# Shared experts' third product: fourteen tiles of 128 tokens in place of sixteen of 112

## The chip, the cores and the metric

One core of a Trainium2 chip runs the whole program. The metric is device time in microseconds, the median over executions. Beside it stands one profiled execution, whose trace gives every row below. TensorE is PE, VectorE DVE, ScalarE ACT, GpSimd POOL, SyncE SP.

## The reference

Two layers act on `x` (16 batches of 112 tokens, width 256): each adds a cross-attention on a context of 375 rows and then a feed-forward part. The change lies in the feed-forward part of the first layer, a mixture of experts. Two shared experts see every token:

```python
def _swiglu_stacked(x, w1, b1, w2, b2, w3, b3):
    p1 = jnp.einsum('btd,ndh->nbth', x, w1) + b1[:, None, None, :]
    p2 = jnp.einsum('btd,ndh->nbth', x, w2) + b2[:, None, None, :]
    glu = jax.nn.silu(p1) * p2
    return jnp.einsum('nbth,nhd->nbtd', glu, w3) + b3[:, None, None, :]
...
shared = _swiglu_stacked(x, sw1, sb1, sw2, sb2, sw3, sb3).mean(axis=0)
return shared + routed
```

`routed` is the weighted sum of two out of eight routed experts for each token. Everything is float32, the hidden width is 512, so the third product contracts over 2 x 512 for both shared experts at once.

## The kernel before

The program is written by hand for the five engines, each with its own ordered list of instructions; semaphores order them against each other. The sixteen batches are worked in four groups of four (`G = 4`, `GS = 448` tokens). The loop over `i` of each engine takes the attention of group `i` and, woven into it, the feed-forward part of group `i - 1`; also woven in are keys and values for the second layer (`keys`, `values`). After the loop the last group's feed-forward part runs by itself, then 35 tiles of the routed experts, then the second layer.

For one group of the shared experts:

- `up(i, m)` on PE (L1087), for eight blocks `m` of the hidden width: two products into two PSUM banks, 448 tokens as moving columns. It waits for `glu_ready` of an earlier block, since the banks come round again.
- `silus(i, m)` on ACT (L897) takes the first bank, `glu(i, m)` on DVE (L511) multiplies it with the second into `gluT[:, m, :]`, hidden on the partitions, tokens along the free axis.
- `down(i, j)` on PE (L1102), for each of the four batches `j`: eight products accumulate in one bank; the 112 tokens of the batch are the stationary columns, 256 columns of `sw3` the moving ones. In the trace each of these float32 products is two records.
- `shared_out(i, j)` on DVE (L518) adds the bank to `x_res`, the running residual, 112 tokens on the partitions. It signals `sh_read`, which frees the bank for `down(i, j + 2)` and for the next group's `up`.

What stands around it in PE's order is written out by hand. For `i = 1` (group 0): `keys(5)`, `down(0, 0)`, `down(0, 1)`, `values(5)`, `down(0, 2)`, `keys(6)`, the turning of group 2's inputs, `down(0, 3)` in two halves with `values(6)` between, `keys(7)`, `inputs_in(2)`, `values(7)`. For `i = 3` (group 2): `keys(13)` and `down(2, 0)`, then after the loop `hidden_over(3)` (L999, transposes of group 3's normalized rows), `down(2, 1)`, `gated(3)`, `keys(14)`, `down(2, 2)`, `positions(3)`, `down(2, 3)`, `up(3, 0)`, `keys(15)`, `up(3, 1)` to `up(3, 7)`, `down(3, 0)` to `down(3, 3)`, with the first transposes of the routed experts' rows (L1435) before and in the last.

On DVE the last stretch reads: `slotted(3)` (places of the tokens in the routed experts' rows), `keys(14)`, `shared_out(2, 2)`, `shared_out(2, 3)`, `rows_behind`, `tiles_counted`, `glu(3, 0)`, `keys(15)`, `glu(3, 1)`, `segments_begun` and `experts_of_tiles`, `glu(3, 2)`, `rows_of_tiles`, `glu(3, 3)` and on, bookkeeping between the glus. `keys(b)` is three DVE instructions (L524, L528, L530) that split keys into three bfloat16 parts; they need ACT's eviction (L903), and PE's next keys need the first of them (`k_read`).

POOL adds biases to `x_res` (L331), raises variances to the power -1/2 (L324, L326), and scatters the tokens' rows to the routed experts by indirect DMA (L355, and rows of zeros, L393). SP loads weights (L276) and, when all is scattered, the experts' rows (L1332). ACT copies the chosen expert's weights in the routed part (L1406).

Of the kernel before, what the change touches and what calls it, by code (L numbers as in the profile page):

```python
# [11 lines left out]
ALU = mybir.AluOpType  # L12
# [21 lines left out]
NTILE = DONE[-1]  # L34
SEG = NG * E

NV = 10
# [27 lines left out]
def first_layer(nc, ctx, stages, then, dram, x_res, xh_moe, weight1, weight2, slots, expert_row, row_base, weights, mhalf, ps, bank, ident, ones, tiles_ready, scattered, new_semaphore, pool_semaphore, block):  # L65
# [5 lines left out]
    def sem(name):  # L71
# [15 lines left out]
    cb = sb("cb", [S, 1])  # L87
    bo_row = sb("bo_row", [1, D])
    bo_b = sb("bo_b", [S, D])
# [19 lines left out]
    x1T = sb("x1T", [P, C, GS])  # L109
    silu = sb("silu", [P, 2, GS])  # L110

    iota = sb("iota", [S, E])
# [23 lines left out]
    ntile = sb("ntile", [S, NG, E])  # L136
    prod = sb("prod", [S, NG, E, E])
    before_e = sb("before_e", [S, NG, E])
# [22 lines left out]
        "s_ps", "s_read", "keep_ready", "kept", "max_ready", "p_ready", "pT_ps", "pT_ready", "u_ps", "uT_ready", "o_ps", "o_read",  # L161
        "l_ps", "l_read", "p12_ps", "silu_ready", "glu_ready", "sh_ps", "sh_read", "sb3_added", "beta_added",
        "k_ps", "k1_ready", "k_read", "k2_ready", "k3_ready", "v_ps", "v_ready", "va_ready",
# [16 lines left out]
    def down_in(i, j):  # L180

        return (4 if i == NG - 1 else 0) + j % 2

    def values_in(b):
# [114 lines left out]
    def _(pool):  # L299
# [58 lines left out]
        for i in range(NG):  # L358
            if i + 1 < NG:
                mask((i + 1) * G)  # L360
                if i == 0:
                    power("x", 1)
                for j in range(1, G):
                    mask((i + 1) * G + j)
                if i:
                    power("x", i + 1)
                    pool.wait_ge(s["slots_ready"], i)
                    add_bias(i - 1)
            else:
                pool.wait_ge(s["slots_ready"], i)  # L370
                add_bias(i - 1)
                scatter(i - 1, range(2))
            power("a", i)
            if i + 1 == NG:
                scatter(i - 1, range(2, G))
            power("h", i)
            if 1 <= i < NG - 1:
                pool.wait_ge(s["sh_read"], (i - 1) * G + 2)
                add_beta(pool, i + 1)
                scatter(i - 1)  # L380
# [18 lines left out]
    def _(v):  # L399
# [105 lines left out]

        def glu(i, m):
            v.wait_ge(s["silu_ready"], i * U + (m + 1))
            if i and m == 0:

                v.wait_ge(s["sh_ps"], i * G)  # L510
            V.scalar_tensor_tensor(gluT[:, m, :], bank[up_in(i, m)[1]][:, 0:GS], sb12[:, 1, m:m + 1], silu[:, m % 2, :],  # L511
                                   ALU.add, ALU.mult).then_inc(s["glu_ready"], 1)

        def shared_out(i, j):
            b = i * G + j
            v.wait_ge(s["sb3_added"], i + 1)
            v.wait_ge(s["sh_ps"], b + 1)
            V.scalar_tensor_tensor(x_res[:, b, :], bank[down_in(i, j)][0:S, 0:D], 1.0 / SE, x_res[:, b, :], ALU.mult, ALU.add).then_inc(s["sh_read"], 1)  # L518

        def keys_read(b):  # L520
# [92 lines left out]
        def tiles_counted():  # L613

            V.memset(upto[:, 0, :], 0.0).then_inc(done, 1)
            v.wait_ge(done, n())
            V.tensor_tensor(over[:], counts[:].rearrange("p g e -> p (g e)").unsqueeze(2).to_broadcast([S, SEG, NT_E]),
                            steps[:].unsqueeze(1).to_broadcast([S, SEG, NT_E]), ALU.is_gt).then_inc(done, 1)
            v.wait_ge(done, n())
            V.tensor_reduce(upto[:, 1:, :].rearrange("p g e -> p (g e)"), over[:], axis=AX_X, op=ALU.add).then_inc(done, 1)  # L620
            v.wait_ge(done, n())
            V.tensor_tensor(ntile[:], upto[:, 1:, :], upto[:, 0:NG, :], ALU.subtract).then_inc(done, 1)
            V.tensor_reduce(before_g[:], upto[:], axis=AX_X, op=ALU.add).then_inc(done, 1)
            n()
            v.wait_ge(done, n())
            V.tensor_tensor(prod[:], lower[:].unsqueeze(1).to_broadcast([S, NG, E, E]),
                            ntile[:].unsqueeze(2).to_broadcast([S, NG, E, E]), ALU.mult).then_inc(done, 1)
            v.wait_ge(done, n())
            V.tensor_reduce(before_e[:], prod[:], axis=AX_X, op=ALU.add).then_inc(done, 1)
# [128 lines left out]
        for i in range(1, NG):  # L758
# [7 lines left out]
            o_out(b)  # L766
            output_stat(b)
            if i == 1:
                keys_read(b)
            glu(i - 1, 0)  # L770
            u_out(b + 1)
# [39 lines left out]
            if i + 1 < NG:  # L811
                input_normalized(i + 1)
                shared_out(i - 1, 0)
                keys(b + 1)
                shared_out(i - 1, 1)
                shared_out(i - 1, 2)
                keys(b + 2)
# [18 lines left out]
        shared_out(i - 1, 2)  # L836
        shared_out(i - 1, 3)
        rows_behind()
        tiles_counted()
        glu(i, 0)  # L840
        keys(15)
# [15 lines left out]
        for j in range(G):  # L857
            shared_out(i, j)
        experts["vector"](v, lambda m: second["vector_beside"](v, n, m))
        second["vector"](v, n)  # L860

    @block.scalar
    def _(a):
        A = nc.scalar.activation
        a.dma_start(wq_t, dram["wq_t"].rearrange("(c p) n -> p c n", p=P)).then_inc(s["qk_in"], 16)
        a.dma_start(cols[:], dram["qkv_bias"]).then_inc(s["bias_in"], 16)
        a.dma_start(bo_row[:], dram["bo"].rearrange("(o n) -> o n", o=1)).then_inc(s["bias_in"], 16)
        a.dma_start(ident[:], dram["identity"]).then_inc(s["ident_in"], 16)
# [70 lines left out]
        for i in range(1, NG):  # L939
# [26 lines left out]
            if i + 1 < NG:  # L966
                keys(b + 1)
                if b + 1 < NV:
                    values(b + 1)
                keys(b + 2)  # L970
                turned_over("x", i + 1, xhT)
                if b + 2 < NV:
                    values(b + 2)
                if b + 3 < NV:
# [12 lines left out]
        for m in range(1, U):  # L987
            silus(NG - 1, m)
        experts["scalar"](a, second["scalar_beside"])
        second["scalar"](a)  # L990

    @block.tensor
    def _(t):
# [73 lines left out]
        def up(i, m, halves=range(2)):  # L1067
            if m == 0 and 0 in halves:
# [3 lines left out]
                else:  # L1072
                    t.wait_ge(s["sh_read"], i * G)
                if i == 0:
                    t.wait_ge(s["v_ready"], G)
            elif m == 1:
# [3 lines left out]
                else:  # L1080
                    t.wait_ge(s["sh_read"], i * G)
            elif m > 1:
# [8 lines left out]
        def down(i, j, blocks=range(U)):  # L1091
            b = i * G + j
            if 0 in blocks:
                if j < 2:
                    t.wait_ge(s["glu_ready"], i * U + (U if i < NG - 1 else U - 1))
                else:
                    t.wait_ge(s["sh_read"], b - 1)
# [72 lines left out]
        for k in range(C):  # L1170
            mm(bank[2][0:S, D:2 * D], rep[:, 1, k, :], wo[:, k, :], start=k == 0, stop=False)
        mm(bank[2][0:S, D:2 * D], ones[0:1, 0:S], bo_row[:], start=False, stop=True).then_inc(s["fold_ps"], 1)
        p_T(0)
# [28 lines left out]
        for i in range(1, NG):  # L1202
# [44 lines left out]
            if i + 1 < NG:  # L1247
                down(i - 1, 1)
                values(b + 1)
                down(i - 1, 2)  # L1250
                keys(b + 2)
                t.wait_ge(s["pos_read"], i)
                inputs_over(i + 1)
                down(i - 1, 3, range(U // 2))
                if b + 2 < NV:
                    values(b + 2)
                down(i - 1, 3, range(U // 2, U))
                if b + 3 < NV:
# [15 lines left out]
        positions(i)  # L1274
        down(i - 1, 3)
        up(i, 0)
# [15 lines left out]
        t.wait_ge(s["rw_in"], 3 * 16 * E)  # L1292
        experts["tensor"](t, second["tensor_beside"], lambda: t.wait_ge(s["sh_read"], B))
        second["tensor"](t)
# [188 lines left out]
def second_layer(nc, tensors, first, routed, dram, out, x_res, weight1, weight2, slots, mhalf, ps, bank, ident, new_semaphore, pool_semaphore):  # L1483
# [473 lines left out]
    def scalar_beside(a, m):  # L1957

        if m == 3:
            a.wait_ge(first["sh_read"], B)  # L1960
            for q in range(2):
# [442 lines left out]
def build_program(nc, dram, outs):  # L2404
    with ExitStack() as ctx, ExitStack() as semaphores:
# [39 lines left out]
        with ExitStack() as lent:  # L2445
# [12 lines left out]
            ("sw1", [P, SE, C, H], F32), ("sw2", [P, SE, C, H], F32), ("xh_moe", [S, B, D], F32), ("sw3", [P, SE, HM, D], F32),  # L2458
            ("gluT", [P, SE * HM, GS], F32)))

# [70 lines left out]
```

## Time and profile before

| | us |
|---|---|
| three runs | 756.74, 758.62, 762.70 |
| median | 758.62 |
| profiled execution | 762.75 |
| span of its trace | 760.9 |
| mean granted PE clock, share of full | 0.987 |

The span is the stretch from the first to the last instruction of the trace; the execution's own time has 1.85 us around it. Stretches below are in us from the span's start. A record marked `xN` stands for N instructions merged. Behind an instruction, in brackets, stands how long its engine had been idle and what released it. A busy engine is not always one that sets the end: the chain of waits is followed back from the last instruction.

### The profile page before, as it was taken

To read this page: it belongs to the slowest core of one execution; us is meant where nothing else is said; L and a number is where in the kernel's file an instruction comes from. 1 tells how busy PE (TensorE), PEld (TensorE's weight loads), DVE (VectorE), ACT (ScalarE), POOL (GpSimd) and SP (SyncE) were. 2 spreads that over 40 slices of the span, in tenths; PEclk is the share of its full clock that TensorE was granted. 3 is DMA by queue.
4 is the path that set the end of the run, shared out by engine and by line. 5 is a ranking of instruction groups with operands and counts; after the bars stand their busy time and mean duration, and the time that the engine had idled before them with its cause. 6 is when DMAs were issued, how large, how long until landed. Compare 5 with 4: busy or idle time off the path is not lost.

```text
span 760.9 us, 15535 instructions
## 1 busy us (share of the span) xinstructions
PE 733.5 (96%) x5784; PEld 562.2 (74%) x5784; DVE 462.3 (61%) x1052; ACT 310.7 (41%) x556; POOL 272.8 (36%) x320
## 2 busy tenths in 40 slices
PE   7998999999999999999999999999998999899996
PEld 4785667765766675699999998988766667677775
DVE  4676573457546578634444555738577878688625
ACT  1323211331133131235555454544245765465571
POOL 4975234252230433502200514223733335205051
PEclk9998999999999999999999999999999999999999
DMA  9799733532341295823353322344887676754101
GB/s 258 212 279 314 203 115 119 171 91 81 119 127 52 95 385 180 299 44 87 112 146 98 114 84 85 127 139 127 244 220 195 163 187 176 189 145 124 28 2 50
DMA packets 73068, 113.87 MB, mean 150 GB/s; under 512 B 14929, under 2 KB 59346, under 8 KB 71074
## 3 DMA queue, kind: packets, MB, share of 16 engines
q1 hardware_dynamic: 60928, 80.17, 36.3%
q10 hardware_dynamic: 5906, 17.03, 8.3%
q0 software_dynamic: 6160, 15.67, 6.6%
q8 instruction: 47, 0.77, 0.4%
q14 instruction: 27, 0.22, 0.1%
HBM read 84.27 MB, written 28.41 MB: 148 GB/s over the span
## 4 chain that ended last, share of the span: by engine, by line
PE 82%; DVE 4%; SPq 3%; DMA 3%; ACT 2%; POOL 2%; issue 2%; another core or an unknown queue 1%; ACTq 0%; DVEq 0%; POOLq 0%
PE ps L1452 15%; PE ps L1087 12%; PE ps L1461 7%; PE ps L1102 7%; PE ps L2175 5%; PE ps L2204 5%; PE ps L2195 4%; PE ps L1121 4%; PE ps L1133 3%; PE ps L2168 2%; PE ps L1057 2%; PE ps L1029 2%; PE ps L2149 2%; SPq L208 2%; PE ps L2104 2%
## 5 line engine op out<-in xcount | busy, mean ns | idle before, releaser
L1825 DVE TENSOR_REDUCE mxh<-ps 112x2 f32<-112x750 f32 x128 | 115.3, 933 | 36.1 <-PE ps L2175 33.0
L1452 PE MATMUL ps<-rowsT,w 128*128 128x128 f32 x1120 | 130.8, 275 | 0.0
L1452 PEld LDWEIGHTS ps<-rowsT,w 128*128 128x128 f32 x1120 | 128.0, 192 | 0.1
L2025 ACT ACTIVATE d_pT<-ps 125x448 f32<-125x448 f32 x192 | 92.1, 548 | 49.1 <-PE ps L2195 41.9
L1087 PE MATMUL ps<-x1T,sw 128*128 128x448 f32 x256 | 101.4, 540 | 0.0
L1406 ACT ACTIVATE w<-rw 128x1024 f32 x70 | 73.8, 1056 | 63.5 <-PE ps L1452 56.0
L1087 PEld LDWEIGHTS ps<-x1T,sw 128*128 128x128 f32 x256 | 47.7, 191 | 38.8 <-issue 35.9
L1345 POOL DMA_DIRECT2D yscr<-y x35 | 19.8, 565 | 154.8 <-DVE y L1379 154.8
L1461 PE MATMUL ps<-rw,h 128*128 x280 | 66.4, 380 | 0.0
L2175 PE MATMUL ps<-kst,qst 96*112 96x375 bf16 x256 | 59.4, 337 | 3.5 <-ACT d_xhT L1944 1.9
L897 ACT ACTIVATE silu<-ps,sb 128x448 f32<-128x448 f32 x32 | 20.3, 634 | 96.9 <-PE ps L1087 88.9
L1102 PE MATMUL ps<-sw,gluT 128*112 128x256 f32 x256 | 57.8, 379 | 0.0
L2195 PE MATMUL ps<-qst,kst 128*128 128x112 bf16 x768 | 53.9, 216 | 2.8 <-ACT d_pT L2025 1.8
L1461 PEld LDWEIGHTS ps<-rw,h 128*128 128x128 f32 x280 | 50.7, 190 | 6.8 <-issue 1.4
L2195 PEld LDWEIGHTS ps<-qst,kst 128*128 128x128 bf16 x768 | 43.7, 99 | 15.0 <-issue 6.1
L1102 PEld LDWEIGHTS ps<-sw,gluT 128*112 128x112 f32 x256 | 44.8, 177 | 10.5 <-issue 0.4
L1364 DVE TENSOR_TENSOR h<-ps,rb 128x512 f32<-128x512 f32 x35 | 24.1, 690 | 38.2 <-PE ps L1452 38.2
L1368 DVE TENSOR_TENSOR h<-ps,rb 128x512 f32<-128x512 f32 x35 | 24.2, 691 | 35.2 <-PE ps L1452 28.3
L355 POOL DMA_INDIRECT xg<-xh_moe,places x32 | 32.9, 1028 | 28.7 <-PE ps L1087 20.4
L1706 POOL DMA_INDIRECT yg<-yscr,slots x32 | 32.1, 1002 | 23.1 <-ACT d_pT L2025 13.3
L511 DVE SCALAR_TENSOR_TENSOR gluT<-ps,sb,silu 128x448 f32<-128x448 f32 x32 | 21.8, 682 | 29.6 <-ACT silu L897 28.5
L2175 PEld LDWEIGHTS ps<-kst,qst 96*112 96x112 bf16 x256 | 25.1, 131 | 17.0 <-issue 5.8
(257 smaller groups left out, 1198.0 us busy)
## 6 DMA issues: line engine op xcount, KB each, us to landing
kst<-kscr SPq DMA_DIRECT2D x39, 378.0 KB, 5.6
rw<-in_rw SPq DMA_DIRECT2D x24, 512.0 KB
kscr<-ka SPq DMA_DIRECT2D x16, 567.0 KB
cT<-in_ctx_t SPq DMA_DIRECT2D x17, 378.0 KB, 4.6
ctxT<-in_ctx_t SPq DMA_DIRECT2D x16, 378.0 KB
ctxn<-in_ctx SPq DMA_DIRECT2D x16, 336.0 KB
qst<-qscr ACTq DMA_DIRECT2D x12, 448.0 KB, 6.7
rows<-xg SPq DMA_DIRECT2D x35, 128.0 KB
```

The lines of the kernel that those rows point to most:

```text
L355: pool.indirect_dma_start(out=dram["xg"], out_offset=bass.IndirectOffsetOnAxis(ap=places[0:S, k, b:b + 1], axis=0), in_=xh_moe[:, b, :], i ...
L1087: last = mm(bank[up_in(i, m)[k]][:, 0:GS], (sw1, sw2)[k][:, e, c, h * P:(h + 1) * P], x1T[:, c, :], start=c == 0, stop=c == C - 1)
L1102: last = mm(bank[down_in(i, j)][0:S, 0:D], gluT[:, m, j * S:(j + 1) * S], sw3[:, e, h, :], start=m == 0, stop=m == U - 1)
L1406: A(w12[:, k, :, :], (rw1, rw2)[k][:, e, :, :], ACT.Copy).then_inc(s[("w1_ready", "w2_ready")[k]], 1)
L1452: last = mm(bank[1 + 2 * q + k][:, block], w12[:, k, c, block], rowsT[:, q, c * P:(c + 1) * P], start=c == 0, stop=c == C - 1)
L1461: last = mm(y_bank(n)[:, 0:D], h2[:, q, m * P:(m + 1) * P], rw3[:, e, m, :], start=m == 0, stop=m == HM - 1)
L1706: pool.indirect_dma_start(out=yg[:, j, k, :], out_offset=None, in_=yscr[0:DONE[i] * P, :], in_offset=bass.IndirectOffsetOnAxis(ap=slots[0: ...
L1825: V.tensor_reduce(mxh[:, b % 2, 2 * g:2 * g + 2], ps[0:S, p:p + 2, 0:K], axis=AX_X, op=ALU.max).then_inc(s["s_max"], 1)
L2025: A(pT[:, q % 2, k, :], bank[4 + k][0:KC, 0:QUAD * S], ACT.Exp).then_inc(s["p_ready"], 1)
L2175: last = mm(pair_bank(("score", b, g), k)[0:S, 0:K], qst[i % 2][0:DEPTH, h, j * S:(j + 1) * S], kst[b % 4][0:DEPTH, h, 0:K], start=True, s ...
L2195: last = mm(bank[4 + k][:, h * S:(h + 1) * S], kst[b % 4][:, QUAD * q + h, k * KC:k * KC + P], qst[i % 2][:, QUAD * q + h, j * S:(j + 1) * ...
L2204: last = mm(bank[7][32 * h:32 * h + HD + 1, q * S:(q + 1) * S], values[:, k, QUAD * q + h, :], pT[:, q % 2, k, h * S:(h + 1) * S], start=k ...
```

## The change

Seven tiles of 128 tokens cover eight batches. In each pair of groups the last batch of the even group (batch 3 or 11) is dealt out: 16 of its tokens go to each of seven tiles, behind the 112 tokens of the other batches. So groups 0 and 2 have three tiles, groups 1 and 3 four (`SHARED`).

- `gluT` has 4 x 128 columns a block. In even groups `glu` is three instructions: the three own batches' tokens, the 48 dealt tokens of these tiles, and 64 tokens put at the tail for the next group. In odd groups it is one, into slots of 128 apart. `carry` (DVE) moves the 64 tokens of all eight blocks from the tail into the odd group's slots; the odd group's first `glu` waits for it.
- `down` has 128 stationary columns. `shared_out` first copies the bank's partitions 96 to 127 to `extra`, then adds partitions 0 to 111 to `x_res` as before.
- `load_spread`, on ACT's queue, waits for that copy and issues a DMA that moves the 16 dealt rows from partitions 112 to 127 of `extra` to their places in `spread`, which lies in the memory of `rep`. `spread_out` on DVE adds the seven returned pieces to `x_res`: for batch 3 in the loop for `i = 3`, for batch 11 beside the routed experts.
- PE's and DVE's orders change in the loop for `i = 1`: PE has `down(0, 0)`, `values(5)`, `down(0, 1)`, `keys(6)`, the turning, `down(0, 2)` in two halves; DVE has `keys(5)` ahead of `shared_out(0, 0)`. After the loop `down(2, 3)` is gone.
- `prod` and `bo_row` move into memory that other tensors have.

```diff
+EXTRA = P - S
+PAIR_TILES = GS * 2 // P
+SHARED = (0, G - 1, PAIR_TILES, PAIR_TILES + G - 1, 2 * PAIR_TILES)
...
+    def load_spread(eng, i, j):
+        d = SHARED[i] + j
+        eng.wait_ge(s["extra_ready"], d + 1)
+        if d == PAIR_TILES:
+            eng.wait_ge(s["glu_ready"], (i - 1) * U + U)
+        at = d % PAIR_TILES * EXTRA
+        eng.dma_start(spread[at:at + EXTRA, :], extra[S:P, d % 2, :]).then_inc(extra_out[d % 2], 16)
+    def extra_free(eng, d):
+        if d >= 2:
+            eng.wait_ge(extra_out[d % 2], 16 + d // 2 * 16)
...
+        def carry(i):
+            v.wait_ge(s["sh_ps"], SHARED[i])
+            V.tensor_copy(gluT[:].rearrange("p m (j t) -> p m j t", t=P)[:, :, :, S:P],
+                          gluT[:, :, (G - 1) * P:(G - 1) * P + G * EXTRA].rearrange("p m (j t) -> p m j t", t=EXTRA)).then_inc(done, 1)
+            n()
...
-            V.scalar_tensor_tensor(gluT[:, m, :], bank[up_in(i, m)[1]][:, 0:GS], sb12[:, 1, m:m + 1], silu[:, m % 2, :],
-                                   ALU.add, ALU.mult).then_inc(s["glu_ready"], 1)
+            if i % 2:
+                part(slots_of[:, :, 0:S], 0, GS, S, True)
+            else:
+                own, last = (G - 1) * S, (G - 1) * EXTRA
+                part(slots_of[:, 0:G - 1, 0:S], 0, own, S)
+                part(slots_of[:, 0:G - 1, S:P], own, last, EXTRA)
+                part(gluT[:, m, (G - 1) * P:(G - 1) * P + G * EXTRA].rearrange("p (j t) -> p j t", t=EXTRA), own + last, S - last, EXTRA, True)
         def shared_out(i, j):
-            b = i * G + j
+            b, d = i * G + j, SHARED[i] + j
+            v.wait_ge(s["sh_ps"], d + 1)
+            extra_free(v, d)
+            V.tensor_copy(extra[P - 32:P, d % 2, :], bank[down_in(i, j)][P - 32:P, 0:D]).then_inc(s["extra_ready"], 1)
             v.wait_ge(s["sb3_added"], i + 1)
-            v.wait_ge(s["sh_ps"], b + 1)
             V.scalar_tensor_tensor(x_res[:, b, :], bank[down_in(i, j)][0:S, 0:D], 1.0 / SE, x_res[:, b, :], ALU.mult, ALU.add).then_inc(s["sh_read"], 1)
+        def spread_out(q):
+            b = 2 * q * G + G - 1
+            tiles = (q + 1) * PAIR_TILES
+            v.wait_ge(extra_out[0], 16 + (tiles + 1) // 2 * 16)
+            v.wait_ge(extra_out[1], 16 + tiles // 2 * 16)
...
+            V.scalar_tensor_tensor(x_res[:, b, :], spread, 1.0 / SE, x_res[:, b, :], ALU.mult, ALU.add).then_inc(done, 1)
...
         shared_out(i - 1, 2)
-        shared_out(i - 1, 3)
+        carry(i)
...
         keys(13)
+        load_spread(a, NG - 2, 0)
         turned_over("h", NG - 1, x1T)
+        load_spread(a, NG - 2, 1)
         gates_up(NG - 1)
         keys(14)
+        load_spread(a, NG - 2, 2)
         silus(NG - 1, 0)
...
-                last = mm(bank[down_in(i, j)][0:S, 0:D], gluT[:, m, j * S:(j + 1) * S], sw3[:, e, h, :], start=m == 0, stop=m == U - 1)
+                last = mm(bank[down_in(i, j)][:, 0:D], gluT[:, m, j * P:(j + 1) * P], sw3[:, e, h, :], start=m == 0, stop=m == U - 1)
...
         positions(i)
-        down(i - 1, 3)
         up(i, 0)
```

In the loop `load_spread` stands on ACT behind the keys' and the values' evictions of the same block; for group 3 two issues follow the last silu and two stand beside the second routed tile. The waits on `sh_read` follow the new count of tiles, with a wait on `extra_ready` beside each.

## Rows read from the trace of the kernel before

**Rows 1.** The page: busy us, share and instructions; costliest groups (busy, mean ns).
```profile
PE 733.5 (96%) x5784; PEld 562.2 (74%) x5784; DVE 462.3 (61%) x1052; ACT 310.7 (41%) x556; POOL 272.8 (36%) x320
...
L1461 PE MATMUL ps<-rw,h 128*128 x280 | 66.4, 380 | 0.0
...
L1102 PE MATMUL ps<-sw,gluT 128*112 128x256 f32 x256 | 57.8, 379 | 0.0
...
L1461 PEld LDWEIGHTS ps<-rw,h 128*128 128x128 f32 x280 | 50.7, 190 | 6.8 <-issue 1.4
...
L1102 PEld LDWEIGHTS ps<-sw,gluT 128*112 128x112 f32 x256 | 44.8, 177 | 10.5 <-issue 0.4
```

**Rows 2.** Stretches: length, busy us of each engine, PE clock, DMA share, GB/s.
```profile
76.00:116.70 40.70, 40.70 (x161) 26.81 (x161) 26.74 (x92) 8.95 (x16) 11.32 (x12) 0.96 0.59 159
116.70:147.60 30.90, 30.66 (x134) 23.26 (x133) 12.00 (x26) 6.29 (x11) 10.18 (x9) 1.00 0.41 135
...
292.00:316.80 24.80, 24.80 (x68) 12.49 (x67) 22.14 (x45) 5.24 (x8) 15.37 (x14) 1.00 0.72 245
...
331.00:456.00 125.00, 125.00 (x956) 118.62 (x955) 62.68 (x111) 67.83 (x91) 26.47 (x33) 1.00 0.35 99
```

**Rows 3.** The chain of waits from 225 to 345 us: start, us, what.
```profile
253.58 0.68 DVE gluT L511
...
274.22 0.96 PE ps L999 x8
...
286.57 3.52 PE ps L1102 x16
...
293.10 2.54 PE ps L1121 x8
295.64 21.20 PE ps L1087 x56
316.84 10.36 PE ps L1102 x48
```

**Rows 4.** Waits from 290 to 335 us: us in all, times, longest.
```profile
PEld ps L1087 <- DVE gluT L511: 1.2, 3, 0.6
```

**Rows 5.** Timeline of DVE: start, us, line, operation, idle time before and its releaser.
```profile
290.97 0.75 DVE L518 SCALAR_TENSOR_TENSOR x_res<-ps,x_res 112x256 f32<-112x256 f32 x2
...
294.85 0.68 DVE L511 SCALAR_TENSOR_TENSOR gluT<-ps,sb,silu 128x448 f32<-128x448 f32 x1
296.58 0.95 DVE L524 TENSOR_TENSOR kr<-ps,ka 128x756 f32<-128x756 f32 x1 [1.05 <-ACT ka L903]
297.56 0.55 DVE L528 CAST ka<-kr 128x756 bf16<-128x756 f32 x1
...
299.36 0.69 DVE L511 SCALAR_TENSOR_TENSOR gluT<-ps,sb,silu 128x448 f32<-128x448 f32 x1 [0.26 <-ACT silu L897]
...
303.18 0.18 DVE L654 SCALAR_TENSOR_TENSOR at_first<-first,row_of 112x32 f32<-112x32 f32 x1
303.29 0.15 DVE L656 TENSOR_SCALAR at_first<-first 112x1 f32<-112x1 f32 x1
...
303.66 0.67 DVE L511 SCALAR_TENSOR_TENSOR gluT<-ps,sb,silu 128x448 f32<-128x448 f32 x1
304.25 1.30 DVE L665 TENSOR_TENSOR started<-started,jump 112x1120 f32<-112x1120 f32 x1
...
306.83 0.68 DVE L511 SCALAR_TENSOR_TENSOR gluT<-ps,sb,silu 128x448 f32<-128x448 f32 x1
```

**Rows 6.** Timeline of ACT and its queue: a DMA issue, a table load, weight copies.
```profile
1.81 0.55 ACTq L867 DMA_DIRECT2D bo_row<-in_bo  x1
...
275.83 1.28 ACT L937 ACT_TABLE_LOAD   x1
...
320.56 2.00 ACT L1406 ACTIVATE w<-rw 128x1024 f32 x2 [3.04 <-DMA rw<-in_rw]
```

**Rows 7.** Timeline of PE: the last keys of group 0's block.
```profile
139.25 2.78 PE L1121 MATMUL ps<-cT,wk 128*128 128x378 f32 x8 [0.24 <-ACT va L911]
```

More of the change, by code:

```diff
@@ L87, in first_layer @@
     cb = sb("cb", [S, 1])
-    bo_row = sb("bo_row", [1, D])
+    extra = sb("extra", [P, 2, D])
+    bo_row = extra[0:1, 1, :]
     bo_b = sb("bo_b", [S, D])
@@ L136, in first_layer @@
     ntile = sb("ntile", [S, NG, E])
-    prod = sb("prod", [S, NG, E, E])
+    prod = over[:].rearrange("p g t -> p (g t)")[:, 0:NG * E * E].rearrange("p (g e f) -> p g e f", g=NG, e=E)
     before_e = sb("before_e", [S, NG, E])
@@ new lines, in glu, with part @@
+        def glu(i, m, carried=0):
+            v.wait_ge(s["silu_ready"], i * U + (m + 1))
+            if m == 0:
+                if i % 2:
+                    v.wait_ge(done, carried)
+                elif i:
+                    v.wait_ge(s["sh_ps"], SHARED[i])
+            def part(to, first, tokens, width, sign=False):
+                at = slice(first, first + tokens)
+                op = V.scalar_tensor_tensor(to, bank[up_in(i, m)[1]][:, at].rearrange("p (j t) -> p j t", t=width), sb12[:, 1, m:m + 1],
+                                            silu[:, m % 2, at].rearrange("p (j t) -> p j t", t=width), ALU.add, ALU.mult)
+                if sign:
+                    op.then_inc(s["glu_ready"], 1)
+            slots_of = gluT[:, m, :].rearrange("p (j t) -> p j t", t=P)
+            if i % 2:
+                part(slots_of[:, :, 0:S], 0, GS, S, True)
[4 more added lines that the diff above has]
+                part(gluT[:, m, (G - 1) * P:(G - 1) * P + G * EXTRA].rearrange("p (j t) -> p j t", t=EXTRA), own + last, S - last, EXTRA, True)
@@ L767, in _ @@
             output_stat(b)
+            if i == NG - 1:
+                spread_out(0)
             if i == 1:
                 keys_read(b)
-            glu(i - 1, 0)
+            glu(i - 1, 0, n.now() if i == 1 else carried)
             u_out(b + 1)
@@ L812, in _ @@
                 input_normalized(i + 1)
[L813 to L817, printed above, removed]
-                shared_out(i - 1, 3)
+                if i % 2:
+                    keys(b + 1)
+                    shared_out(i - 1, 0)
+                    shared_out(i - 1, 1)
+                    keys(b + 2)
+                    shared_out(i - 1, 2)
+                    carry(i)
+                    carried = n.now()
+                else:
+                    shared_out(i - 1, 0)
+                    keys(b + 1)
+                    shared_out(i - 1, 1)
+                    shared_out(i - 1, 2)
+                    keys(b + 2)
+                    shared_out(i - 1, 3)
                 offsets(i + 1)
@@ L836, in _ @@
         shared_out(i - 1, 2)
-        shared_out(i - 1, 3)
+        carry(i)
+        carried = n.now()
         rows_behind()
         tiles_counted()
-        glu(i, 0)
+        glu(i, 0, carried)
         keys(15)
@@ L858, in _, with beside @@
             shared_out(i, j)
-        experts["vector"](v, lambda m: second["vector_beside"](v, n, m))
+        def beside(m):
+            if m == 3:
+                spread_out(1)
+            second["vector_beside"](v, n, m)
+        experts["vector"](v, beside)
         second["vector"](v, n)
@@ L988, in _, with beside @@
             silus(NG - 1, m)
-        experts["scalar"](a, second["scalar_beside"])
+        load_spread(a, NG - 1, 0)
+        load_spread(a, NG - 1, 1)
+        def beside(a, m):
+            if m == 1:
+                load_spread(a, NG - 1, 2)
+                load_spread(a, NG - 1, 3)
+            second["scalar_beside"](a, m)
+        experts["scalar"](a, beside)
         second["scalar"](a)
@@ L1080, in up @@
                 else:
-                    t.wait_ge(s["sh_read"], i * G)
+                    t.wait_ge(s["sh_read"], SHARED[i])
+                    t.wait_ge(s["extra_ready"], SHARED[i])
             elif m > 1:
@@ L1171, in _ @@
             mm(bank[2][0:S, D:2 * D], rep[:, 1, k, :], wo[:, k, :], start=k == 0, stop=False)
-        mm(bank[2][0:S, D:2 * D], ones[0:1, 0:S], bo_row[:], start=False, stop=True).then_inc(s["fold_ps"], 1)
+        mm(bank[2][0:S, D:2 * D], ones[0:1, 0:S], bo_row, start=False, stop=True).then_inc(s["fold_ps"], 1)
         p_T(0)
@@ L1247, in _ @@
             if i + 1 < NG:
-                down(i - 1, 1)
-                values(b + 1)
-                down(i - 1, 2)
+                if i % 2:
+                    values(b + 1)
+                    down(i - 1, 1)
+                else:
+                    down(i - 1, 1)
+                    values(b + 1)
+                    down(i - 1, 2)
                 keys(b + 2)
@@ L1253, in _ @@
                 inputs_over(i + 1)
-                down(i - 1, 3, range(U // 2))
+                behind = shared_tiles(i - 1) - 1
+                down(i - 1, behind, range(U // 2))
                 if b + 2 < NV:
                     values(b + 2)
-                down(i - 1, 3, range(U // 2, U))
+                down(i - 1, behind, range(U // 2, U))
                 if b + 3 < NV:
@@ L1292, in _ @@
         t.wait_ge(s["rw_in"], 3 * 16 * E)
-        experts["tensor"](t, second["tensor_beside"], lambda: t.wait_ge(s["sh_read"], B))
+        experts["tensor"](t, second["tensor_beside"], lambda: t.wait_ge(s["sh_read"], SHARED[NG]))
         second["tensor"](t)
@@ L1959, in scalar_beside @@
         if m == 3:
-            a.wait_ge(first["sh_read"], B)
+            a.wait_ge(first["sh_read"], SHARED[NG])
             for q in range(2):
```

32 lines of the change are left out of this document (21 added, 11 removed).

## The prediction

> **What bounds the kernel now.** First the page's busy table, then the stretches, then the chain of waits, then the engine timelines where the chain turns. TensorE (PE) works 96% of the span [rows 1]. By stretches it is never idle from 76.0 to 116.7 us, idle 0.24 us of the next 30.9, never idle from 292.0 to 316.8 and through the first 125 us of the routed experts [rows 2]. So in the first layer a product taken from PE is worth its own time, unless another engine comes out as the next late one. That engine has to be looked for stretch by stretch: VectorE (DVE) is busy 12.0 of 30.9 us where group 0's third product runs, but 22.1 of 24.8 us where group 3's first products run [rows 2]. From 225 to 345 us the chain of waits says the same: it stays on PE except from 253.6 to 274 us, where it leaves at a glu, a DVE product of the hidden activations, and runs over DVE and POOL (bias, scatters, powers) until PE turns group 3's rows [rows 3]. And in the stretch of the last group PE's weight loads already waited three times for DVE's products, 0.6 us at the longest [rows 4].
>
> **What is removed.** Sixteen tiles of eight products become fourteen. A product is two records of 256 moving columns, so a tile is 16 records; three tiles in a row took 10.36 us [rows 3], that is 3.45 us a tile. Two tiles: 6.91 us. They go from two places: one from group 0's block (around 130 us), one from group 2's (the 16 records at 286.57 us [rows 3]). Each remaining product has 128 stationary columns in place of 112, with the same 256 moving ones. The routed experts' third product has just that shape and takes 380 ns a record against 379 [rows 1], so I take the remaining tiles at no extra cost. Their weight loads take 190 ns against 177, and lie beside the products [rows 1].
>
> The Trainium skill (TensorE: Matmul & The Clock Gate, LDWEIGHTS) has the weight load grow with the number of its columns. The trace agrees in sense, 177 to 190 ns [rows 1]. If that load set PE's pace, the change would save 2.8 us instead of 6.9 (a rival, below).
>
> **What is added on DVE.** (1) In groups 0 and 2 each of eight glu instructions becomes three over the same 448 columns. One glu holds DVE 0.59 us (303.66 to 304.25), and two short instructions stand 0.11 us apart (303.18 to 303.29) [rows 5]. Two more of them cost 2 x 0.11 = 0.22 us a glu; the ends are 0.15 (without the short one's own columns) and 0.36 (its whole 0.18 us, twice). I take 0.22: short rows are the nearest.
>
> The Trainium skill (VectorE: DVE Perf Modes, the TRN2 errata) gives a fixed 120 cycles at 0.96 GHz to an instruction that reads PSUM, and a larger measured one, and advises against many small ones. By the 120 the split costs an estimated 0.25 us a glu, and the sum below would be 0.03 us smaller.
>
> (2) Each tile's 32 last rows are copied out of PSUM, 256 columns. The nearest row is the eviction of the same bank and columns, 0.75 us for two, so 0.38 us [rows 5]; fourteen are 5.3 us, and two evictions (0.75 us) go. (3) One carry in each pair of groups copies 512 columns between SBUF places: 0.37 us by the cast of 756 columns in 0.55 us, 0.67 us by the glu's rate [rows 5]; I take 0.5, the middle, since no row says whether the strided copy keeps the cast's rate. (4) Two additions of returned rows, 0.38 us each.
>
> **What is added on ACT.** Fourteen DMA issues, each behind a wait for the copy (2). An issue holds ACT's queue some 0.55 us [rows 6]. Queued behind it are ACT's evictions of keys, values and queries, for which PE waits, and later a table load (1.28 us [rows 6]) and the silus. The first tile's issue in a block follows the keys' eviction, and the eviction behind it belongs to a PE product that only begins when that tile is done and takes 2.5 us; copy and issue take 0.93. So these hide; once, ahead of the last keys of group 0's block, PE waited 0.24 us for ACT's values already [rows 7], with no issue in between. If the cover is gone, an issue costs its 0.93.
>
> **Group 0's tile.** DVE's eight glus grow by 0.22 each in a stretch where it is busy 26.7 of 40.7 us [rows 2] and mostly waits for the next silu, so PE isn't held. In the block behind, PE's order is product, values, product, keys; DVE now reads the keys ahead of the first tile, so the values can start. POOL's addition and scatters wait for the second tile's eviction, which now stands behind the values' product of 2.6 us; POOL is busy 10.2 us of the 30.9 [rows 2] and catches up. The removed 3.45 us is won whole, and all that follows, POOL, SP and DMA with it, moves up by it, since it is released by PE's progress.
>
> **Group 2's tile.** In the time of before (the 3.45 is set aside): the chain over DVE and POOL starts at the glu at 253.58, now 0.22 later, so the turning at 274.22 and PE behind it are 0.22 later too [rows 3]. The table load for the gates now stands behind the second tile's issue; that delays the choice of experts by some 0.5 us, which PE's third tile covers. Then the fourth tile is gone, and PE goes on at 286.57 + 0.22 with up 0 (3.03 us: 21.20 for seven), the keys (2.54), up 1: free at 295.39 [rows 3]. Up 2 needs glu 0 from DVE. DVE has slots, keys, eviction, carry and the tile counts ahead of it: 0.22 later, plus a copy, less an eviction (even), plus 0.5 for the carry. Glu 0 begins at 294.85 + 0.72 = 295.57 and ends at 296.25 [rows 5]: PE stands 0.86 us. DVE then reads the keys at 296.16, 0.42 before 296.58, because their 1.05 us wait for ACT is gone; the 0.26 wait ahead of glu 1 goes too [rows 5]. From there DVE has no gap: glus 1, 2 and 3 come 0.68 us earlier than before, not 3.45. Up 4 needs glu 2, finished at 303.65: PE, free at 302.40, stands 1.25 us. Up 5 needs glu 3, finished at 306.83. Before, up 5 began at 295.64 + 4 x 3.03 = 307.75 [rows 3]. So PE gains 0.92 of the 3.23 (3.45 less 0.22); 2.3 us become PE's wait for DVE. After that DVE is no longer late. With the dear ends (0.36, 0.67) the gain is 0.61; with the cheap ones (0.15, 0.37) it is 1.1.
>
> **Behind it.** The experts' weights landed at 320.56 [rows 6], ten us before PE's first use after the last tile (316.84 + 10.36 + 3.45 = 330.65 [rows 3]), so 0.9 us earlier on PE meets nothing. ACT's two issues for the last group now stand ahead of the copies of those weights, which need 2 us [rows 6] and can begin when the second tile of four is out, at 316.84 - 0.92 + 6.9 + 0.93 = 323.8: they end at 325.8, 4 us ahead of PE.
>
> **Sum.** 3.45 + 0.92 = 4.4 us. The profiled execution, 762.75 us (span 760.9), becomes 758.4 (span 756.5); the median of the three runs, 758.62, which stands 4.1 under the profiled one, becomes 754.2. The runs shown lie up to 1.9 below and 4.1 above their median.
>
> **Rivals.**
> - Both tiles are won: DVE's margin in the last group is larger than I read (carry and copies run in gaps, the glus are not on PE's path). For it: PE's waits for glus there came to only 1.2 us. Against: DVE's 22.1 of 24.8 us. 758.62 - 6.9 = 751.7. Chance 0.17.
> - Neither is won: DVE's longer glus hold PE in group 0 as well, or the experts' entry (rows fetched behind POOL's scatters) doesn't move. For: DVE's share; against: POOL's scatters are released by PE's ups, and group 0's DVE has a third of its time free. 758.6. Chance 0.14.
> - ACT's order turns it slower: an issue that waits for DVE's copy stands ahead of an eviction that PE needs at once. For: that wait of 0.24 us [rows 7]. It decides from the point at which PE needs the eviction less than 0.93 us after the tile's end. At all fourteen issues it costs 13.0 us against 6.9 won: 764.7. Against: ACT is busy 6.3 of 30.9 us there [rows 2], and PE's next product lies between. Chance 0.09.
> - PE's pace follows the weight loads of 128 columns: 256 x 177 less 224 x 190 ns is 2.8 us in place of 6.9, so 755.8 at the best. Against: the experts' row at 380 ns. Chance 0.05.
>
> **Numbers.** The forecast has 0.55. A measurement of this kernel can tell about 1%, 7.6 us, from no change. Faster by that means under 751.0: the first rival with a run's scatter in its favour, 0.1. Slower means over 766.2: the third with the scatter against it, 0.06. Within: 0.84. The range reaches from the first rival less some scatter, 750.3, to the second with some, 759.8.
>
> **What would show it.** Third-product records 224 in place of 256, still near 379 ns; the stretch of group 0's block 3.4 us shorter with PE full; in the last group's ups PE waiting some 2.3 us for DVE's glus 0 and 2, and DVE with hardly a gap there; ACT's issues with no PE wait behind them. Wrong if PE waits for ACT's evictions behind an issue, if the carry takes over 0.7 us, if a 128-wide product is dearer than 380 ns, or if the stretch of the last ups shows no wait.

## The result and the profile after

The changed kernel takes 754.11 us, the median of ten runs (749.09 to 757.27), against 759.55 us for ten of the kernel before: a ratio of 0.9926, 95% interval 0.9896 to 0.9955, that is 5.6 us less (3.4 to 7.9). The forecast was 754.2 and 4.4 us less. The change is within the 1% that the prediction counted as no change, though its interval does not reach a ratio of 1.

The profiled execution took 752.34 us (span 750.5) against 762.75 (760.9). Those 10.4 us are not what the change gave (the profiled execution of before is the longest of its ten runs), so the span is cut below. The page of the changed kernel, its busy line and its costliest groups, beside [rows 1]:

```profile
PE 721.3 (96%) x5752; PEld 555.8 (74%) x5752; DVE 472.4 (63%) x1100; ACT 310.6 (41%) x556; POOL 271.9 (36%) x320
...
L1186 PE MATMUL ps<-x1T,sw 128*128 128x448 f32 x256 | 101.9, 542 | 2.0 <-DVE gluT L550 2.0
...
L1202 PE MATMUL ps<-sw,gluT 128*128 128x256 f32 x224 | 50.7, 379 | 0.0
...
L1202 PEld LDWEIGHTS ps<-sw,gluT 128*128 128x128 f32 x224 | 42.2, 190 | 6.6 <-issue 0.6
```

The third products are 224 records in place of 256, at the same 379 ns with 128 stationary columns as with 112. The new thing is in the row above them: the ups now stand 2.0 us behind DVE's glus, where the page of before shows no such wait of PE.

The chain of waits after (start, us, what), the first two of group 0's block, the rest beside [rows 3]:

```profile
114.68 3.45 PE ps L1202 x16
...
136.09 3.01 PE ps L1116 x8
...
247.65 0.94 DVE gluT L550 x3
...
268.52 0.96 PE ps L1096 x8
...
289.92 0.67 DVE gluT L550
...
297.95 12.46 PE ps L1186 x32
310.42 10.36 PE ps L1202 x48
```

The same two marks of group 0's block in the chain of before:

```profile
116.71 6.91 PE ps L1102 x32
...
142.03 3.01 PE ps L1019 x8
```

Three stretches between PE's own marks hold both removed tiles. (Group 0's glus in three parts lie ahead of them, where PE has no wait from 76 us on; group 3's copies and issues lie behind them.) B runs from the first third product of group 0 to group 2's queries (L1019 before, L1116 after), C from there to the turning of group 3's rows (L999, L1096), D from the turning to group 3's third products (the x48). By the rows above and [rows 3]: B was 142.03 - 116.71 = 25.32 and is 136.09 - 114.68 = 21.41; C was 274.22 - 142.03 = 132.19 and is 132.43; D was 316.84 - 274.22 = 42.62 and is 41.90. Together: -3.91 + 0.24 - 0.72 = -4.39 us, beside the forecast of 4.4.

What is left of the 10.4 us lies ahead of B (116.71 us before, 114.68 after) and behind D (444.1 and 440.1). It has the size of a difference in TensorE's clock: the mean granted clock of the two executions was 0.987 and 0.996, and 0.009 of the 733.5 us for which TensorE was busy is an estimated 6.6 us. In the start the two differ from 60 to 76 us (columns as in [rows 2]; before, then after):

```profile
60.00:76.00 16.00, 13.46 (x54) 8.20 (x53) 9.56 (x35) 4.65 (x12) 10.95 (x10) 0.77 1.08 323
60.00:76.00 16.00, 12.47 (x58) 7.96 (x57) 9.51 (x31) 4.36 (x12) 11.43 (x10) 0.89 1.09 307
```

From 72 to 76 us the kernel before ran at 0.50, the lower of TensorE's two levels (1.2 of 2.4 GHz); from 64 to 68 us, ahead of the fall, TensorE had been busy 3.32 of 4 us at 1.00.

Over the ten profiled executions of this study the part ahead of B lies between 111.6 and 117.3 us and that behind D between 439.8 and 444.1. The two longest starts are the two with the code of before there: this one and the kernel "order0" below, 117.28 us (which has 440.5 behind D, again with the code of before). One execution each cannot tell whether the new layout shortens the start, but the ratios below can: over the eight kernels with the new layout, the gain by ratio is up to 1.2 us above and up to 0.9 us below that of B, C and D, and the differences add up to 0.1 us. pair1 below has 113.36 us ahead of B, and its ratio is 1. B, C and D repeat to 0.2 us from execution to execution where their code is the same. So the experiments are read by B, C and D, with the ratio beside them for the whole.

At the end of group 2 the new wait is plain. TensorE's timeline after: group 3's up 0, then up 1, ups 2 and 3, and ups 4 to 7 (start, us, line, operation; in brackets the idle time before and its releaser):

```profile
280.72 3.25 PE L1186 MATMUL ps<-x1T,sw 128*128 128x448 f32 x8
...
286.52 3.17 PE L1186 MATMUL ps<-x1T,sw 128*128 128x448 f32 x8
290.65 6.29 PE L1186 MATMUL ps<-x1T,sw 128*128 128x448 f32 x16 [0.96 <-DVE gluT L550]
297.95 12.46 PE L1186 MATMUL ps<-x1T,sw 128*128 128x448 f32 x32 [1.01 <-DVE gluT L550]
```

Up 2 waits for glu 0 and up 4 for glu 2, as forecast (0.86 and 1.25 there). Up 5 stops too, without an idle time of its own in the trace. Ups 4, 5 and 6 one by one:

```profile
297.95 3.27 PE L1186 MATMUL ps<-x1T,sw 128*128 128x448 f32 x8 [1.01 <-DVE gluT L550]
301.13 3.27 PE L1186 MATMUL ps<-x1T,sw 128*128 128x448 f32 x8
304.24 3.17 PE L1186 MATMUL ps<-x1T,sw 128*128 128x448 f32 x8
```

Records of products overlap: the next up begins 0.16 us before the one ahead of it ends, 3.01 us behind its start where nothing stops (21.05 us for seven in order2 below). Behind a stop an up lasts 3.27 us, otherwise 3.17. So up 5 could have begun at 301.06 us; it began at 301.13 and lasts 3.27, and this stop costs 0.07 + 0.10 = 0.17 us.

### The profile page after: what moved, and what is told of

It is laid out like the page before. It is cut to its first block, busy times and chain, and to the rows that moved or that the text cites. A ratio compares the mean times of both kernels' runs of the same rounds, so it can differ in the third digit from the quotient of the medians.

```text
span 750.5 us, 15540 instructions
## 1 busy us (share of the span) xinstructions
PE 721.3 (96%) x5752; PEld 555.8 (74%) x5752; DVE 472.4 (63%) x1100; ACT 310.6 (41%) x556; POOL 271.9 (36%) x320
## 4 chain that ended last, share of the span: by engine, by line
PE 81%; DVE 6%; DMA 3%; ACT 2%; POOL 2%; SPq 2%; issue 2%; another core or an unknown queue 1%; ACTq 0%; DVEq 0%; POOLq 0%
PE ps L1556 15%; PE ps L1186 10%; PE ps L1565 7%; PE ps L1202 6%; PE ps L2308 5%; PE ps L2279 5%; PE ps L2299 4%; PE ps L1221 4%; PE ps L1233 3%; PE ps L1154 3%; PE ps L2272 2%; PE ps L1126 2%; PE ps L2253 2%; PE ps L2208 2%; PE ps L1161 2%
## 5 line engine op out<-in xcount | busy, mean ns | idle before, releaser
L1556 PE MATMUL ps<-rowsT,w 128*128 128x128 f32 x1120 | 130.8, 275 | 0.0
L1556 PEld LDWEIGHTS ps<-rowsT,w 128*128 128x128 f32 x1120 | 128.0, 192 | 0.1
L1202 PE MATMUL ps<-sw,gluT 128*128 128x256 f32 x224 | 50.7, 379 | 0.0
L1202 PEld LDWEIGHTS ps<-sw,gluT 128*128 128x128 f32 x224 | 42.2, 190 | 6.6 <-issue 0.6
L550 DVE SCALAR_TENSOR_TENSOR gluT<-ps,sb,silu 128x336 f32<-128x336 f32 (+3 forms) x64 | 25.8, 444 | 26.1 <-ACT silu L977 24.9
```

The source lines that it names most:

```text
L1202: last = mm(bank[down_in(i, j)][:, 0:D], gluT[:, m, j * P:(j + 1) * P], sw3[:, e, h, :], start=m == 0, stop=m == U - 1)
L1556: last = mm(bank[1 + 2 * q + k][:, block], w12[:, k, c, block], rowsT[:, q, c * P:(c + 1) * P], start=c == 0, stop=c == C - 1)
```

## Experiments

All ratios are against the kernel before, with its 95% interval; 6 to 12 runs of each kernel, with 24 of before beside them on the same chip (median 757.77 us for the four rows below after, 757.84 for the last four). B, C and D are from each kernel's profiled execution, all in us.

| kernel | median us | ratio | us by ratio | B | C | D | B + C + D |
|---|---|---|---|---|---|---|---|
| before | | 1 | | 25.32 | 132.19 | 42.62 | |
| after | 754.11 | 0.9926 [0.9896, 0.9955] | -5.6 | 21.41 | 132.43 | 41.90 | -4.4 |
| pair0 | 753.55 | 0.9956 [0.9936, 0.9976] | -3.3 | 21.41 | 132.20 | 42.63 | -3.9 |
| pair1 | 757.30 | 0.9999 [0.9978, 1.0021] | -0.1 | 25.16 | 132.43 | 41.73 | -0.8 |
| order1 | 751.27 | 0.9917 [0.9885, 0.9949] | -6.3 | 21.41 | 132.45 | 40.15 | -6.1 |
| order2 | 748.80 | 0.9905 [0.9872, 0.9939] | -7.2 | 21.42 | 132.44 | 39.21 | -7.1 |
| order0 | 758.84 | 1.0027 [1.0006, 1.0048] | +2.0 | 25.25 | 132.19 | 42.47 | -0.2 |
| issue_twice | 750.89 | 0.9924 [0.9894, 0.9954] | -5.8 | 21.41 | 132.44 | 41.72 | -4.6 |
| issue_late | 754.19 | 0.9951 [0.9927, 0.9975] | -3.7 | 21.42 | 132.43 | 41.73 | -4.6 |
| order3 | 748.24 | 0.9896 [0.9857, 0.9935] | -7.9 | 21.42 | 131.19 | 39.22 | -8.3 |

**One pair of groups at a time.** pair0 deals out batch 3 only (groups 0 and 1 in seven tiles, groups 2 and 3 as before, fifteen tiles in all), pair1 batch 11 only.

```diff
+DEALT = (0, 3, 7, 7, 7)
+def dealt(i):
+    return i // 2 in (0,)
...
+                wide = P if dealt(i) else S
+                last = mm(bank[down_in(i, j)][0:wide, 0:D], gluT[:, m, j * P:j * P + wide], sw3[:, e, h, :], start=m == 0, stop=m == U - 1)
...
         positions(i)
+        if not dealt(i):
+            down(i - 1, 3)
```

(for pair1: `(1,)` and `DEALT = (0, 0, 0, 3, 7)`)

> Only groups 0 and 1 in seven tiles; groups 2 and 3 as before, in four tiles of 112 each. Theory (each tile is worth what its own stretch leaves): PE from the start of group 0's third product to the next queries takes 3.9 us less than before (25.3 to 21.4), the chain over DVE and POOL and the last group's ups take what they took before, no wait of PE for the glus there; 3.9 us under before, 0.995. Rival (the gain of 5.4 us comes evenly from both tiles): 2.7 us, 0.9964. Rival (the gain lies mostly in the start and the tail, not in the tiles): no more than 1 us.

> Only groups 2 and 3 in seven tiles; groups 0 and 1 as before. Theory: the removed tile of 3.45 us turns into PE's wait for DVE's glus 0 and 2 of the last group, 2 us in all, and 0.2 us of the longer chain over DVE and POOL; from the turning of group 3's rows to its third product 41.9 us in place of 42.6; 0.5 us under before, 0.999 to 1.000. Rival (evenly from both tiles): 2.7 us, 0.9964.

The chain of waits of pair0, the queries of group 2 and the last group:

```profile
136.11 3.01 PE ps L1130 x8
...
268.31 0.96 PE ps L1110 x8
...
289.74 21.21 PE ps L1200 x56
310.94 10.36 PE ps L1218 x48
```

and of pair1:

```profile
270.95 0.96 PE ps L1111 x8
...
300.22 12.46 PE ps L1201 x32
312.68 10.36 PE ps L1219 x48
```

pair0 has seven ups in one stretch of PE without a recorded stop, as before, and its whole gain in B. pair1 has the break ahead of the last four ups and gains 0.8 us of a tile that is worth 3.45, of which 0.16 lie in B, where its code is that of before. So group 0's tile is won whole and of group 2's less than a quarter; the two pairs add up, 3.9 + 0.8 beside 4.4 for both. An even gain from both tiles (0.9964 each) lies outside pair1's interval. Since pair0 has tiles of both widths, the view of its tile gluT sets them side by side (min/median/max ns, first and last start, forms):

```profile
L1218 PEld LDWEIGHTS ps<-sw,gluT x240: 174/177/192, 114.2 to 324.6; 128*112 128x112 f32 x64, 128*128 128x128 f32 x56
L1218 PE MATMUL ps<-sw,gluT x240: 377/379/449, 114.5 to 324.8; 128*112 128x256 f32 x64, 128*128 128x256 f32 x56
```

**DVE's order.** If DVE's place in the queue is what holds the second tile back, its bookkeeping for the routed experts, put behind the glus that PE needs, must give it free. order1 is the changed kernel with only this:

```diff
-        rows_behind()
-        tiles_counted()
         glu(i, 0)
         keys(15)
         glu(i, 1)
+        rows_behind()
+        tiles_counted()
+        glu(i, 2)
         segments_begun()
+        glu(i, 3)
         experts_of_tiles()
-        glu(i, 2)
+        glu(i, 4)
         rows_of_tiles()
```

and so on, each later glu up by one or two places. order2 moves one DMA issue on ACT as well, from ahead of the silu of group 3's first block to behind the keys that follow it:

```diff
-        load_spread(a, NG - 2, 2)
         silus(NG - 1, 0)
         keys(15)
+        load_spread(a, NG - 2, 2)
```

> The changed kernel with DVE's bookkeeping for the routed experts moved behind the glus that PE waits for: glu 0, keys 15, glu 1, counts, glu 2, segments, glu 3, and so on. Theory (DVE's order is what eats group 2's tile): PE's 2.0 us of waits for the glus fall to under 0.8 us (glu 2 still late), 1.2 to 2 us under the changed kernel, 0.990 to 0.991 of before if that has 0.9926. Rival (ACT's order does it: the silu of block 0 stands behind the issue and the table load): no gain, since ACT's list is unchanged. Rival (PE would wait for something else at once): no gain, another releaser in the waits.

> As the one before, and ACT's issue for the third tile of group 2 moved behind the silu of block 0 and the eviction of keys 15, so that the table load runs early. Theory: no wait of PE for glus is left, the stretch from the turning of group 3's rows to its third product takes 39.2 to 39.9 us (41.9 in the changed kernel), 2.0 to 2.7 us under the changed kernel, 0.989 of before. Rival (a later stage takes it back: the experts' rows wait for POOL's scatters or the weights' copies): the stretch is shorter, the first routed tile not earlier.

PE's waits from 76 to 335 us in the changed kernel (us in all, times, longest):

```profile
PE ps L1186 <- DVE gluT L550: 2.0, 2, 1.0
PE ps L1221 <- issue: 1.0, 1, 1.0
PE ps L1096 <- DVE xh_moe L448: 0.2, 1, 0.2
```

in order1:

```profile
PE ps L1221 <- issue: 1.0, 1, 1.0
PE ps L1186 <- DVE gluT L550: 0.5, 1, 0.5
PE ps L1096 <- DVE xh_moe L448: 0.2, 1, 0.2
```

and in order2 the waits for the glus are gone. Its chain of waits:

```profile
265.49 0.96 PE ps L1096 x8
...
283.65 21.05 PE ps L1186 x56
304.70 10.36 PE ps L1202 x48
```

The seven ups are one piece again, and D is 39.21: 3.41 us under before, about the tile's worth. The first routed tile (L1556) begins 53.30 us behind the turning instead of 55.99, so no later stage takes it back up to there. So the wait was DVE's order, by 1.75 us in D (1.58 against pair1's 41.73, whose carry was as short as order1's), and the rest ACT's issue, by 0.94. The issue's part is read on ACT's timeline of the changed kernel:

```profile
285.87 0.51 ACTq L204 DMA_DIRECT2D rep<-extra  x1
286.47 1.28 ACT L977 ACT_TABLE_LOAD   x1 [8.55 <-DVE extra L568]
287.76 0.63 ACT L977 ACTIVATE silu<-ps,sb 128x448 f32<-128x448 f32 x1
```

The issue waits for DVE's copy; the table load for the silus, which the kernel before makes at 283.62 us, 6.5 us ahead of up 0, stands behind the issue, and the silu behind both. In the changed kernel DVE comes to glu 0 only at 289.92, so nobody notices. In order1 DVE comes earlier and stands 1.81 us ahead of glu 0 for the silu. That makes its list late, and PE stops for glu 2, at up 4 (it takes ups 1 to 3 without a stop):

```profile
287.00 0.68 DVE L550 SCALAR_TENSOR_TENSOR gluT<-ps,sb,silu 128x448 f32<-128x448 f32 x1 [1.81 <-ACT silu L977]
...
294.79 12.46 PE L1186 MATMUL ps<-x1T,sw 128*128 128x448 f32 x32 [0.50 <-DVE gluT L550]
```

**Is the issue alone worth anything, and is the order alone?** issue_late is the changed kernel with only the second diff above. order0 is the kernel before, sixteen tiles, with the first.

> The changed kernel with only ACT's issue for the third tile of group 2 moved behind the silu of block 0 and the eviction of keys 15; DVE's order as in the changed kernel. Theory: DVE's order alone sets glu 0, so the stretch from the turning of group 3's rows to its third product stays at 41.9 us. Rival (ACT's order is a second cause by itself): 1 us off the stretch, as order2 has 0.9 us less than order1.

> The kernel before (sixteen tiles) with DVE's order of the run order1 in the last group, nothing else. Theory: before the change PE had next to no wait for the glus there, so the order alone gives 0.2 us at most; ratio 0.998 to 1.002. Rival (the order is a gain by itself, whatever the tiles): the 1.7 us that order1 is shorter than the changed kernel in that stretch, 0.998 or less, with that stretch 1.7 us shorter than before.

issue_late has D at 41.73, and PE waits 1.8 us for glus in two places: nothing moves while DVE is late. order0 has D at 42.47 against 42.62: with sixteen tiles the order had only a stop of 0.15 us at up 5 to mend (seven ups took 21.20 us before [rows 3], without any stop 21.05). Its ratio, 1.0027 with an interval just above 1 and outside what was expected, is 2 us that B, C and D do not show (they are 0.2 us shorter); where they lie is open.

**Twice the issues.** Every returned piece is sent a second time, on the same queue, to memory that nobody reads.

```diff
+        eng.dma_start(dram["twice"][d], extra[S:P, d % 2, :]).then_inc(extra_out[d % 2], 16)
         eng.dma_start(spread[at:at + EXTRA, :], extra[S:P, d % 2, :]).then_inc(extra_out[d % 2], 16)
```

> The changed kernel with every returned piece sent twice by ACT's queue: the second issue writes a place in DRAM that nobody reads. Theory (ACT's issues hide): each adds 0.5 us to ACT, PE waits no longer behind the evictions of keys, values and queries; at the one place where the table load and the silu of block 0 stand behind an issue, glu 0 is not held either, since DVE is later; the time of the changed kernel within 1 us, 0.992 to 0.994 of before. Rival (ACT's issues are on PE's path): fourteen times 0.5 us, 7 us longer, 1.001 of before, PE waiting for ACT in the blocks of groups 0 to 2.

Fourteen more issues, and B, C and D are those of the changed kernel to 0.2 us. ACT's queue has the room.

**The chain ahead of the turning.** C is what the longer glus cost, and C ends with POOL's scatters and powers. order3 is order2 with the places of group 2's tokens worked out on DVE ahead of the fifth glu of that group in place of behind it:

```diff
+            if i == NG - 1:
+                slotted(i - 1)
             glu(i - 1, 4)
-            slotted(i - 1)
+            if i < NG - 1:
+                slotted(i - 1)
```

> The run order2, and in addition the slots of group 2 stand ahead of its glu 4 on DVE, so that POOL's chain (bias, scatters, powers) ahead of the turning of group 3's rows starts some 0.9 to 1.2 us earlier. Theory (that chain, 0.24 us longer by the glus in three parts, ends last there, and PE's 1.1 us of idle time hang on it): queries of group 2 to the turning 131.4 to 131.6 us in place of 132.44, 0.8 to 1.0 us under order2. Rival (PE waits for the keys' chain over DVE all the same): no change.

The chain of waits of order3:

```profile
135.07 3.01 PE ps L1119 x8
...
266.26 0.96 PE ps L1099 x8
...
284.43 21.05 PE ps L1189 x56
305.48 10.36 PE ps L1205 x48
```

C is 131.19, 1.25 us under order2's (0.8 to 1.0 was expected) and 1.0 under before's. The two last waits of the list above, 1.0 and 0.2 us, are gone, and from 76 to 335 us the view of waits has no line for PE at all. At 748.24 us, ratio 0.9896, this version beats both kernels; that it beats order2 rests on C, since the intervals of the two ratios overlap.

## Why the prediction was right

The forecast of 754.2 us stands 0.1 us from the median, and the sum of 4.4 beside 4.39 in the three stretches. The last digits are luck: two terms were off by half a microsecond each way, and the median of before, 758.62 in three runs, was 759.55 in ten, so that by the medians the change took off 5.4 us and not 4.4.

- **The tiles and the width.** 224 records at 379 ns, loads at 190 beside them: as forecast. The rival of the weight loads (2.8 us in place of 6.9) falls by pair0's two rows, loads of 177 and up to 192 ns beside products of 379, and by the pace: a tile of 16 records takes 3.45 us at either width.
- **Group 0's tile** gave 3.91 us where 3.45 was forecast. The other 0.46 is the wait for ACT's values ahead of the last keys [rows 7]: 0.24 us idle, and 0.24 more because keys behind a wait took 2.78 and now 2.54. The prediction read this wait as the place where ACT's issues might hurt; with the block in a new order it is gone. In the three executions with the old order (before, order0, pair1) ACT began that eviction 0.8 to 1.0 us behind the end of the values' product, in the seven with the new one 0.04 us behind it; what ACT waited for there no view shows, and no run has the new order with sixteen tiles. So the 0.46 us is the wait's, but that the order took it away is argued. In the stretch from 116.7 us on PE is now full, 27.30 of 27.30 us, and DVE has 12.4 busy (the second stretch below is that of group 3's ups):

```profile
116.70:144.00 27.30, 27.30 (x121) 21.01 (x120) 12.39 (x26) 6.98 (x14) 10.15 (x9) 1.00 0.51 167
...
290.00:312.00 22.00, 20.34 (x57) 10.53 (x58) 20.16 (x38) 4.17 (x7) 13.92 (x14) 1.00 0.81 274
```

- **Three instructions for a glu.** Forecast +0.22 us, measured +0.23: from the glu at 253.58 to the turning at 274.22 it was 20.64 [rows 3] and is 268.52 - 247.65 = 20.87. C shows the same, +0.24, and pair0, where group 2's glus are whole, has none of it (132.20). The Trainium skill (VectorE: DVE Perf Modes, the TRN2 errata) gives a fixed cost to each instruction that reads PSUM, by which 0.25 was estimated; the trace agrees, with 0.23. The larger measured term that the prediction mentions is given there for a copy between SBUF places.
- **Group 2's tile** gave 0.72 - 0.24 = 0.48 us where 0.92 was forecast. That is below the forecast's dear end too (0.61). The mechanism is the forecast's, shown by order1 and order2: DVE's order, with PE standing at ups 2 and 4. One part of it was missing: that ACT's issue, with the table load and the silu behind it, is next in line to hold glu 0. The size is off in two terms. First, glu 0 began 289.92 - 268.52 = 21.40 us behind the turning, before 20.63 [rows 3, 5]: 0.77 later, where 0.50 was forecast (0.72 less the chain's 0.22: the carry alone). The mis-sized step is "a copy, less an eviction (even)". DVE's timeline after:

```profile
285.40 0.43 DVE L568 COPY extra<-ps 32x256 f32<-32x256 f32 x1
285.87 0.42 DVE L570 SCALAR_TENSOR_TENSOR x_res<-ps,x_res 112x256 f32<-112x256 f32 x1
286.21 0.58 DVE L536 COPY gluT<-gluT 128x512 f32<-128x512 f32 x1
286.71 0.21 DVE L671 TENSOR_SCALAR pad_f<-run,partition 128x8 f32<-128x8 f32 x1
...
289.92 0.67 DVE L550 SCALAR_TENSOR_TENSOR gluT<-ps,sb,silu 128x448 f32<-128x448 f32 x1
```

And of before, where the bookkeeping begins behind the two evictions of [rows 5]:

```profile
291.63 0.22 DVE L609 TENSOR_SCALAR pad_f<-run,partition 128x8 f32<-128x8 f32 x1
```

Copy and eviction hold DVE 286.21 - 285.40 = 0.81 us, two evictions held it 291.63 - 290.97 = 0.66; they begin 16.88 us behind the turning, before 16.75; the carry is 0.50 (forecast 0.5). That is 0.15 + 0.13 + 0.50, less 0.01 in the bookkeeping, 0.77. A copy of 32 partitions costs 0.43 us and 0.47 to the next start, against 0.38 forecast. Of the carry's 0.50, 0.16 belong to this execution: pair1, issue_twice and issue_late have it at 0.42 us of its own time instead of 0.58, and D at 41.73 instead of 41.90. Second, a stop costs PE more than its bracket: between order2, which has none of these stops, and the changed kernel D differs by 2.69 us, for 0.96 + 1.01 = 1.97 us of recorded waits. The forecast's 2.3 us (0.86, 1.25 and 0.15 at up 5) came from glus' ends alone. Beside these, up 1 begins 5.80 us behind up 0 in the changed kernel and 5.55 before [rows 3]; order2 has these 0.25 us too. They were not forecast; what holds PE there was not tested.
- **Later ups.** After up 4 the forecast left DVE 0.15 us late at up 5 (PE free at 303.65 + 3.03 = 306.68, glu 3 finished at 306.83) and on time from there on. So it is: the stop at up 5 costs 0.17 us, and up 7 begins 3.01 us behind up 6 (304.24, 307.25).
- **ACT's issues** are 0.51 us as a rule (0.64 the first, forecast 0.55), and no wait of PE's from 76 to 335 us follows one in the changed kernel. The rival of ACT's order (764.7 us) falls by that and by the time itself; issue_twice shows that even a second issue at each place costs B, C and D nothing. Its mechanism does exist at one of fourteen places: 0.94 us, from the point at which DVE is early enough, by order1 against order2.
- **The other rivals.** Both tiles won, 751.7 us: pair1 rules it out for the change as it stands, and order2 shows what it needs. Neither won, 758.6: pair0 rules it out.

Of the things that would have shown the forecast wrong only the carry came near (0.58 us for the second, 0.42 for the first, against a limit of 0.7).

## What to carry to other kernels

Work taken from the engine that bounds the span is won only as far as the next late engine's own order lets it; find that engine stretch by stretch, and look at what stands in its queue ahead of the result that the first one needs, since moving bookkeeping there can give more than the change gave in the same stretch (here 1.75 us beside 0.72, and 0.15 before the change made room for it). A DMA issue that waits for another engine holds up all behind it on its queue, a table load too, so it goes behind the work that somebody needs soon. And cut the span into stretches between marks of one engine before a difference between two profiled executions is read, and look at the granted clock of each: here 6.0 of 10.4 us lay outside the stretches that the change moved.

## What the runs showed of the hardware that had not been expected

- A stop of TensorE costs more than its recorded idle time: 0.46 us for 0.24 (group 0's keys), 2.69 for 1.97 at ups 2, 4 and 5. For the ups the rows say where it lies. 0.16 us are the overlap of records that is lost (the profile models their ends): an up's eight records last 3.17 us, and the next up begins 3.01 behind their start. 0.10 more are in the first up behind the stop, 3.27 us in place of 3.17. A stop as short as the one at up 5, 0.17 us in all, leaves no idle time in the trace.
- The same copy of 512 columns between SBUF places took 0.42 us in group 0 and 0.58 in group 2 in the profiled executions of the changed kernel and of order2, and 0.42 in both places in order1, order3, issue_twice and issue_late. What lengthened it is open.
- A start in which the DMA engines are busy 0.98 of the time (the first 76 us after) varied by some 5 us between executions, while the stretches B, C and D repeated to 0.2 us. The granted clock from 60 to 76 us lay between 0.77 and 1.00 in the ten.
